# Two mixture-of-experts layers on one core: register loads moved behind a matmul, router scores with the gate weights stationary, a routing chain reordered, and a key tile written by DMA

## The chip, the cores and the metric

The kernel runs on 1 core of one Trainium2 chip. The metric is the device time of one execution in microseconds. Each TensorE figure below is for that core alone; no other core works at the same time.

## The reference

Two layers work on x, 1024 tokens (2 sequences of 512) of 256 channels. Each layer takes a layernorm of x and adds an attention and a mixture of experts, both of the same normalised input:

```python
xn = layernorm(x)
x = x + attention_0(xn) + experts_0(xn)
xn = layernorm(x)
x = x + attention_1(xn) + experts_1(xn)
```

Attention 0 is causal softmax attention with 16 query heads of 16 channels and 4 key heads. Attention 1 is linear attention over 16 heads with the feature map elu + 1. A router gives each token its experts:

```python
logits = xn @ gate.T
topv, topi = top_k(logits, K)          # layer 0: K = 4 of E = 16, hidden 448
weight = softmax(topv)                 # layer 1: K = 2 of E = 8, hidden 128, softmax over all 8
y = sum over k of weight[k] * down[e](silu(gate[e](xn)) * up[e](xn)),  e = topi[k]
```

Layer 1 also has one shared expert that every token passes through.

## The kernel before, in words

**The engines' programs.** The kernel is written engine by engine: `sync` (SP, which issues the large DMAs), `gpsimd` (constants and the gathers and scatters of rows), `scalar`, `vector` and `tensor`. Each engine runs its own list in order, and semaphores (`wait_ge`, `then_inc`) tie the lists together. An instruction that waits holds up everything behind it on its engine.

**Preamble of layer 0.** After the layernorm (lines 711 to 735) TensorE transposes xn into xT (`transpose_x`, 1050), ScalarE and VectorE copy it out of PSUM (556, 737), and `logits` (1060) multiplies xT, as the stationary operand, with the gate weights of 16 columns: 16 matmuls in 32 passes. VectorE then runs `choose` (742): it copies the logits, finds the best eight per token with their indices, compares the indices with a row of numbers (`onehot`), adds up `member` (which experts a token goes to) and `earlier` (running sums of member over the eight token tiles, seven adds that depend on each other), and norms the weights. `ranks` (1067) turns member and earlier, with two matmuls, into a rank of each token within its expert. `first_slots` (781) and `pair_slots` (796) make a slot in the sorted order for each pair of token and expert, `tile_experts` (803) makes a table `tab` that tells for each of the 47 tiles of 128 rows which expert it belongs to and which slot of the weight ring that expert lies in, `split_slots` (819) splits each slot into tile and row, and `place_ids` (827 on VectorE, 1077 on TensorE) builds one-hot matrices and multiplies them, four times, until every slot knows its token. `integer_ids` (843) makes the integer lists with which GpSimd gathers rows.

Between these steps TensorE makes the keys and queries of attention 0: the k projection (1139), four blocks `q_block` (1142), v (1173), and `select` (1149), which spreads heads to the partition layout of the scores by multiplying with 0/1 matrices `sel`. ScalarE writes the selected keys to `ka` and the queries to `qa` (583). Keys and queries are split into a high and a low part; VectorE makes the low part (`low_part`, 893). Odd heads need the keys in partitions 64 to 127, with zeros in the others: GpSimd copies the upper half of `ka` to a second tile `kup`, and zeroes the rest of both (540 to 544).

**The loop of layer 0.** `mixed_steps` (78) writes out by hand one list of steps that all engines follow: for each of the 47 tiles the steps rows, gate, up, hidden, down and turn, with score, probability, causal and value steps of the attention strewn in between. On TensorE a tile is: `gate` (its rows against the gate half of the expert's weights, 4 passes), the transposes of the next rows, `up` (4 passes), `down` of the tile before (8 passes) and `turn` (4 transposes). The expert differs from tile to tile, so TensorE reads the ring slot from `tab` into a register (`value_load`) and uses it in the address. It does so here:

```python
if kind == "gate":
    slot = slot_of(m, t)
    loaded = nc.tensor.value_load(m.tab[0:1, 1, t:t + 1], min_val=32, max_val=32 * m.E)
    pe.wait_ge(m.w_loaded, loaded)
...
elif kind == "down":
    slot_d = slot_of(m, t)
```

SP loads expert weights into a ring of three: the first three at the start, each other one when the tiles of the expert three before are done (`other_experts`, 428, which first waits for `tab`).

**Layer 1.** The results of the experts come back, are weighted and added, and attention 0 is projected and added (702). Then come layernorm, transposes, logits and choose as before, with 8 experts and 2 choices. TensorE makes q (1331), ranks, k and v (1339), the shared expert (1320), the product of keys and values (1350), the placements (1353), the second half of the shared expert, and then the attention products (1362), which wait for `sh_sb`, the shared expert's hidden product on VectorE (1011 to 1018). VectorE does routing steps between the eight key features (984 to 1008). At the end `light_tiles` (1100) runs 23 tiles with all expert weights in SBUF.

## Time and profile before

| | |
|---|---|
| runs shown | 578.86, 576.79, 578.72 us; median 578.72 us |
| profiled execution | 579.69 us, its span 577.7 us |
| mean granted TensorE clock | 0.943 of full speed |
| TensorE matmul busy | 507.4 us, 88% of the span |
| VectorE, ScalarE, GpSimd busy | 298.3, 184.2 and 155.3 us |
| DMA | 56.92 MB, mean 99 GB/s |

The span runs from the first to the last instruction; some 2.0 us lie around it. Busy times don't add up to the span, since engines work side by side. The preamble of layer 0 ends at about 69 us, the loop of tiles at about 418 us, and layer 1 begins with its layernorm at about 446 us. PEclk in a row is the clock that was granted to TensorE, as a part of 2.4 GHz: 0.50 is 1.2 GHz.

### The profile page before, as it was taken

Reading aid. Unit: us, or ns where it says so; the run is one execution under the profiler, and the core shown is the slowest. Engines: PE = TensorE matmul, PEld = TensorE weight load, DVE = VectorE, ACT = ScalarE, POOL = GpSimd, SP = SyncE. Lnnn points to the kernel's source line nnn. Section 1 sums busy time; section 2 is a strip of 40 time slices with the busy share of each in tenths; the row PEclk is TensorE's granted clock in tenths of the full one; section 3 lists DMA queues with packets and bytes.
Section 4 is the critical chain, followed back from the end, with each engine's and each line's share of the span. In section 5 each row is a group of like instructions: output and inputs, shape, how many; then the busy total and the mean of one; then the engine's idle time right before and its main releaser. Section 6 shows DMA issues by size and latency. Waiting matters only on the chain.

```text
span 577.7 us, 8154 instructions
## 1 busy us (share of the span) xinstructions
PE 507.4 (88%) x2333; PEld 332.7 (58%) x2333; DVE 298.3 (52%) x933; ACT 184.2 (32%) x430; POOL 155.3 (27%) x172
## 2 busy tenths in 40 slices
PE   2998789899999999999999999999968599889970
PEld 2645356566666566666666665666626544678850
DVE  6789134444444445454445444453359657724545
ACT  1143312122333423333334334333342145104420
POOL 6022313223222222232222222211200000576550
PEclk9989679999999999999999999999976889999995
DMA  8610103422343224313413311110062620243226
GB/s 282 210 61 0 47 18 134 141 76 96 134 137 129 90 78 137 125 45 125 135 39 133 130 39 34 37 28 21 20 228 85 235 72 0 65 106 87 83 83 218
DMA packets 23000, 56.92 MB, mean 99 GB/s; under 512 B 4592, under 2 KB 11120, under 8 KB 22960
## 3 DMA queue, kind: packets, MB, share of 16 engines
q1 hardware_dynamic: 15760, 37.78, 19.4%
q0 software_dynamic: 6720, 18.36, 10.7%
q8 instruction: 23, 0.38, 0.3%
q10 hardware_dynamic: 480, 0.26, 0.2%
q14 instruction: 17, 0.14, 0.1%
HBM read 43.93 MB, written 12.45 MB: 98 GB/s over the span
## 4 chain that ended last, share of the span: by engine, by line
PE 80%; DVE 12%; issue 4%; DMA 2%; ACT 1%; POOL 0%; SPq 0%; DVEq 0%; POOLq 0%; ACTq 0%
PE ps L1223 26%; PE ps L1241 15%; PE ps L1232 4%; PE ps L1284 3%; PE ps L1110 3%; PE ps L1255 3%; PE ps L1274 3%; PE ps L1339 2%; DVE acc L881 2%; PE ps L1063 2%; PE ps L1209 2%; PE ps L1124 2%; PE ps L1331 2%; PE ps L1385 1%; PE ps L1056 1%
## 5 line engine op out<-in xcount | busy, mean ns | idle before, releaser
L1223 PE MATMUL ps<-m0wug,xgT 128*128 x376 | 165.2, 563 | 9.6 <-issue 9.1
L945 DVE CUSTOM_DVE_ANT_0 xT<-ps,mask_qk 128x128 f32<-128x128 f32 (+3 forms) x128 | 62.3, 487 | 107.4 <-PE ps L1255 107.3
L536 POOL DMA_INDIRECT m0y<-vf,m0dest x47 | 49.8, 1059 | 188.8 <-DVE vf L938 188.8
L1223 PEld LDWEIGHTS ps<-m0wug,xgT 128*128 128x128 f32 x376 | 66.7, 194 | 55.4 <-issue 54.1
L648 ACT ACTIVATE pT<-ps 128x512 f32<-128x512 f32 (+3 forms) x128 | 56.0, 442 | 125.8 <-PE ps L1274 125.7
L1241 PE MATMUL ps<-m0wd,hT 112*128 x376 | 91.2, 385 | 2.0 <-issue 1.8
L1241 PEld LDWEIGHTS ps<-m0wd,hT 112*128 112x128 f32 x376 | 68.4, 189 | 18.7 <-issue 10.1
L522 POOL DMA_INDIRECT xg<-m0x,m0ids x47 | 45.6, 969 | 87.6 <-PE ps L1209 74.8
L621 ACT ACTIVATE work<-ps 128x448 f32<-128x448 f32 x47 | 25.6, 545 | 62.4 <-PE ps L1223 62.4
L938 DVE COPY vf<-ps 128x256 f32<-128x256 f32 x47 | 20.0, 425 | 49.4 <-PE ps L1241 49.4
L626 ACT COPY hT<-ps 112x512 f32<-112x512 f32 x47 | 27.5, 586 | 52.6 <-PE ps L1232 52.0
L522 POOL DMA_INDIRECT later<-m1x,m1ids x23 | 21.8, 948 | 83.1 <-DVE m1ids L849 76.4
L932 DVE SCALAR_TENSOR_TENSOR work<-work,ps 128x448 f32<-128x448 f32 x47 | 29.2, 622 | 25.7 <-DVE work L927 13.2
L1274 PE MATMUL ps<-qa,kup 128*128 128x512 f32 (+3 forms) x64 | 32.1, 502 | 1.0 <-ACT pT L648 0.9
L1274 PE MATMUL ps<-qa,ka 128*128 128x512 f32 (+3 forms) x64 | 32.3, 505 | 0.5 <-ACT pT L648 0.5
L927 DVE SCALAR_TENSOR_TENSOR work<-work,ps 128x448 f32<-128x448 f32 x47 | 28.9, 615 | 5.2 <-ACT work L621 5.2
L568 ACT COPY xgT<-ps 128x256 f32<-128x256 f32 x70 | 25.8, 369 | 15.1 <-PE ps L1097 14.4
L1232 PE MATMUL ps<-ident,work 128*112 128x128 f32 x188 | 28.5, 274 | 0.0
L1284 PE MATMUL ps<-pT,vaug 128*32 128x512 f32 (+3 forms) x256 | 25.0, 463 | 2.7 <-DVE pT L973 2.7
L536 POOL DMA_INDIRECT m1y<-vf,m1dest x23 | 22.3, 971 | 15.9 <-DVE vf L873 15.9
L1209 PEld LDWEIGHTS ps<-ident,xg 128*128 128x128 f32 x94 | 13.6, 145 | 21.6 <-issue 21.6
L1255 PE MATMUL ps<-ka,qa 128*128 128x128 f32 (+1 forms) x64 | 23.3, 365 | 1.0 <-DVE rowmax L945 1.0
(247 smaller groups left out, 693.9 us busy)
## 6 DMA issues: line engine op xcount, KB each, us to landing
m0wug<-in_wug SPq DMA_DIRECT2D x16, 896.0 KB, 4.9
m0wd<-in_wd SPq DMA_DIRECT2D x16, 448.0 KB, 6.0
m0wug<-m0y SPq DMA_DIRECT2D x8, 512.0 KB, 4.4
m0wug<-in_wug SPq DMA_DIRECT2D x1, 2048.0 KB, 9.5
pT<-m1y SPq DMA_DIRECT2D x8, 256.0 KB, 4.8
acc<-in_x SPq DMA_DIRECT2D x2, 512.0 KB, 4.2
m0x<-xn SPq DMA_DIRECT2D x1, 1024.0 KB, 8.8
m1x<-xn SPq DMA_DIRECT2D x1, 1024.0 KB, 4.7
```

The lines of the kernel that those rows point to most:

```text
L522: pool.indirect_dma_start(out=target, out_offset=None, in_=m.x_dram, in_offset=bass.IndirectOffsetOnAxis(ap=m.ids[:, n:n + 1], axis=0)).th ...
L536: pool.indirect_dma_start(out=m.y_dram, out_offset=bass.IndirectOffsetOnAxis(ap=m.dest[:, n:n + 1], axis=0), in_=ysb[:, n % YBUF, :], in_o ...
L648: nc.scalar.activation(pT[:, kb % 2, j, kb * P:S], ps[:, 1 + n % 2, kb * P:S], ACT.Exp).then_inc(p_sb, 1)
L927: nc.vector.scalar_tensor_tensor(out=ga[:, t % 2, :], in0=th[:, t % 2, :], scalar=1.0, in1=ps[:, 4, 0:m.H], op0=ALU.add, op1=ALU.mult).the ...
L932: nc.vector.scalar_tensor_tensor(out=hh[:, t % 2, :], in0=ga[:, t % 2, :], scalar=0.5, in1=ps[:, 5, 0:m.H], op0=ALU.mult, op1=ALU.mult).th ...
L945: nc.vector.tensor_tensor_reduce(xT[:, 0, 0:L], ps[:, 0, 0:L], mask_qk[:, S - L:S], 1.0, NEG, ALU.add, ALU.max, rowmax[:, g, i:i + 1]).the ...
L1223: last = mm_(ps[:, bank, 0:m.H], xgT[:, t % 2, c, :], m.wug[:, bass.ds(slot, 1), c, part, :].rearrange("p a n -> p (a n)"), start=c == 0, ...
L1232: last = nc.tensor.transpose(ps[0:m.HP, 7, b * P:(b + 1) * P], hh[:, t % 2, b * m.HP:(b + 1) * m.HP], ident[:])
L1241: last = mm_(ps[:, 6, 0:D], hT[0:m.HP, t % 2, b, :], m.wd[:, bass.ds(slot_d, 1), b, :].rearrange("p a n -> p (a n)"), start=b == 0, stop=b ...
L1255: mm_(ps[:, 0, 0:L], qa[:, h // 2, q0:q0 + P], keys[:, kv, b * S:b * S + L], start=True, stop=True).then_inc(s_ps, 1)
L1274: mm_(ps[:, 1 + n % 2, kt * P:S], keys[:, kv, k0:k0 + P], qa[:, h // 2, k0:(b + 1) * S], start=True, stop=True).then_inc(st_ps, 1)
L1284: last = mm_(ps[32 * j:32 * j + 32, 3, kb * P:S], vaug[:, b * TPS + kb, kv, :], pT[:, kb % 2, j, kb * P:S], start=kb == 0, stop=kb == TPS ...
```

## The change

Five things change.

1. **Register loads.** The two loads that a tile needs (ring slot and count of loaded weights) are made one tile ahead, directly behind the up matmuls of the tile before, and those of tile 0 ahead of the loop. The down step uses the slot that its gate step had, so its own load goes.
2. **Router scores.** `logits` has the gate weights stationary and streams xT, 512 tokens at a time: 8 passes of 512 columns for scores that lie turned (experts by tokens) in PSUM banks 6 and 7. ScalarE copies the first half, VectorE the second, to SBUF (`turned`), and eight transposes bring them to the old layout. Each half waits for its own half of xT, where all waited for both.
3. **Routing chain.** `member` is one reduce (layer 0) or one add (layer 1). `earlier` goes; `ranks` makes the running sums on TensorE with ten narrow matmuls in place of two. In layer 0 `ranks` stands behind q block 0, where it stood behind q block 1. `tile_experts` and the norming of the weights (`weigh`) move behind the placements: in layer 0 behind low_part(5) and ahead of the copy of v, in layer 1 behind `integer_ids` and ahead of the shared expert's products. TensorE waits for `tab` ahead of each loop of tiles, where it waited ahead of the first placement.
4. **Key tiles.** The selection of keys fills partitions 0 to 63 of `ka` only and leaves zeros above. SP copies them by one DMA of 1 MB to partitions 64 to 127 of `kup`, behind the store of xn and ahead of the loads of the other experts. GpSimd's copy and second memset go.
5. **The memset** of the lower half of `kup` goes from the end of GpSimd's constants to their front.

```diff
@@ vector: choose
+                dve.wait_ge(turned_ps, 2 * n + 2)
+                nc.vector.tensor_copy(turned[0:E, S:2 * S], ps[0:E, 7, :]).then_inc(turned_dve, 1)
...
-                link(nc.vector.memset(m.earlier[:, 0, :], 0.0))
-                for t in range(NT - 1):
-                    link(nc.vector.tensor_tensor(m.earlier[:, t + 1, :], m.earlier[:, t, :], m.member[:, t, :], ALU.add))
...
+                        nc.vector.tensor_reduce(m.member[:], m.onehot[:].rearrange("p k t e -> p t e k"), AX.X,
+                                                ALU.add).then_inc(m.member_ready, 1)
@@ vector: layer 0
             choose(m0)
             for n in range(NB):
                 low_part(n)
-            for part in range(3):
-                slots(m0, part)
+            first_slots(m0)
+            pair_slots(m0)
             split_slots(m0)
...
             low_part(4)
             low_part(5)
+            tile_experts(m0)
+            weigh(m0)
             dve.wait_ge(v_ps, 1)
@@ vector: layer 1
-            slots(m1, 2)
+            split_slots(m1)
             key_features(4)
-            split_slots(m1)
+            place_ids(m1, 0)
             key_features(5)
-            place_ids(m1, 0)
             key_features(6)
+            place_ids(m1, 1)
             key_features(7)
-            place_ids(m1, 1)
             integer_ids(m1)
+            tile_experts(m1)
+            weigh(m1)
@@ scalar
+            def turn_logits(m, n):
+                act.wait_ge(turned_ps, 2 * n + 1)
+                nc.scalar.copy(turned[0:m.E, 0:S], ps[0:m.E, 6, :]).then_inc(turned_act, 1)
...
             evacuate_xT(0)
+            turn_logits(m0, 0)
             route_exp(m0)
@@ tensor: logits
+            def logits(m, n):
+                for half in range(2):
+                    pe.wait_ge(xT_act, 2 * n + half + 1)
+                    pe.wait_ge(xT_dve, 2 * n + half + 1)
+                    for c in range(CC):
+                        last = mm_(ps[0:m.E, 6 + half, :], m.gate[:, c, :], xT[:, c, half * S:(half + 1) * S],
+                                   start=c == 0, stop=c == CC - 1)
+                    last.then_inc(turned_ps, 1)
                 for t in range(NT):
-                    for c in range(CC):
-                        last = mm_(ps[:, 4, t * m.E:(t + 1) * m.E], xT[:, c, t * P:(t + 1) * P], m.gate[:, c, :],
-                                   start=c == 0, stop=c == CC - 1)
+                    if t % TPS == 0:
+                        pe.wait_ge((turned_act, turned_dve)[t // TPS], n + 1)
+                    last = nc.tensor.transpose(ps[:, 4, t * m.E:(t + 1) * m.E], turned[0:m.E, t * P:(t + 1) * P], ident[0:m.E, 0:m.E])
                 last.then_inc(m.lg_ps, 1)
@@ tensor: ranks
+                mm_(ps[:, 4, 0:E], before[:], m.member[:, 0, :], start=True, stop=False, skip_group_check=True)
+                for t in range(NT):
+                    mm_(ps[:, 4, (t + 1) * E:(NT + 1) * E].rearrange("p (a e) -> p a e", e=E), onesb[:],
+                        m.member[:, t:t + 1, :].to_broadcast([P, NT - t, E]), start=t == 0, stop=False, skip_group_check=True)
+                mm_(ps[:, 4, E:NT * E], before[:], m.member[:, 1:NT, :].rearrange("p t e -> p (t e)"), start=False, stop=True,
+                    skip_group_check=True).then_inc(m.rank_ps, 1)
@@ tensor: layer 0
             q_block(0)
+            ranks(m0)
             q_block(1)
-            ranks(m0)
...
+            def look_up(t):
+                if t < m0.tiles:
+                    slots[t] = slot_of(m0, t)
+                    loads[t] = nc.tensor.value_load(m0.tab[0:1, 1, t:t + 1], min_val=32, max_val=32 * m0.E)
+            look_up(0)
...
-                        slot = slot_of(m, t)
-                        loaded = nc.tensor.value_load(m.tab[0:1, 1, t:t + 1], min_val=32, max_val=32 * m.E)
-                        pe.wait_ge(m.w_loaded, loaded)
+                        pe.wait_ge(m.w_loaded, loads.pop(t))
...
+                    if kind == "up":
+                        look_up(t + 1)
...
-                    slot_d = slot_of(m, t)
+                    slot_d = slots.pop(t)
@@ sync
             store_xn(m0, 0)
+            sp.wait_ge(qk_in, 4 * NB)
+            sp.dma_start(kup[64:P].bitcast(F32), ka[0:64].bitcast(F32)).then_inc(kup_ready, 16)
             other_experts(m0)
@@ gpsimd
+            pool.memset(kup[0:64].bitcast(F32), 0.0).then_inc(kup_ready, 1)
             pool.memset(ident[:], 0.0).then_inc(pool_c, 1)
...
-            pool.memset(kup[0:64].bitcast(F32), 0.0).then_inc(kup_ready, 1)
-            pool.wait_ge(qk_in, 4 * NB)
-            pool.tensor_copy(kup[64:P], ka[64:P].bitcast(F32)).then_inc(kup_ready, 1)
-            pool.wait_ge(kup_ready, 2)
-            pool.memset(ka[64:P].bitcast(F32), 0.0).then_inc(kup_ready, 1)
-            pool.wait_ge(kup_ready, 3)
```

## Rows read from the trace of the kernel before

**Rows 1.** The page, chain that ended last: share of the span by engine.

```profile
PE 80%; DVE 12%; issue 4%; DMA 2%; ACT 1%; POOL 0%; SPq 0%; DVEq 0%; POOLq 0%; ACTq 0%
```

**Rows 2.** Windows: stretch, its length, busy us (instructions) by engine, PEclk, DMA share, GB/s.

```profile
69.00:418.00 349.00, 334.37 (x1530) 215.30 (x1530) 158.20 (x471) 114.01 (x260) 89.80 (x89) 0.99 0.27 86
```

**Rows 3.** Waits of TensorE: who for whom, us in total, times, longest.

```profile
PE ps L1223 <- issue: 9.1, 16, 1.5
...
PE ps L1241 <- issue: 1.8, 5, 0.6
```

**Rows 4.** Timeline, TensorE: start, us, engine, line, op, out<-in, count [idle before].

```profile
69.27 3.35 PE L1223 MATMUL ps<-m0wug,xgT 128*128 x4 [1.51 <-issue]
...
230.05 1.77 PE L1223 MATMUL ps<-m0wug,xgT 128*128 x4 [0.93 <-issue]
```

**Rows 5.** Timeline, all engines, the preamble.

```profile
6.08 3.50 POOL L540 MEMSET kup<- 64x4096 f32 x1
...
8.21 1.41 DVE L723 TENSOR_SCALAR rstd<-mv 128x8 f32<-128x8 f32 x1
...
15.98 6.98 PE L1063 MATMUL ps<-m0gate,xT 128*128 128x16 f32 x32 [0.83 <-ACT xT L559]
...
22.89 5.92 PE L1139 MATMUL ps<-xT,wk 128*64 128x512 f32 x8
...
27.76 1.37 DVE L766 TENSOR_TENSOR m0earlier<-m0earlier,m0member 128x16 bf16<-128x16 bf16 x7
...
28.74 3.70 PE L1145 MATMUL ps<-xT,wqo 128*128 128x512 f32 x8
...
32.49 1.21 PE L1160 MATMUL ps<-hl,sel 64*128 64x512 f32 x4
...
36.08 0.92 DVE L806 TENSOR_TENSOR work<-m0cnt,iota_p 1x752 f32<-1x752 f32 x1
...
39.74 3.59 POOL L542 CAST kup<-ka 64x4096 fp32r<-64x4096 f32 x1 [30.15 <-ACT ka L590]
...
39.90 3.49 DVE L825 CAST m0splitf<-m0split 128x64 f32<-128x64 int32 x1
...
48.97 0.56 PE L1084 MATMUL ps<-work 128*128 128x47 bf16 x16
...
56.78 0.57 PE L1084 MATMUL ps<-work 128*128 128x47 bf16 x16 [1.51 <-DVE work L840]
...
59.22 7.31 PE L1160 MATMUL ps<-hl,sel 128*128 128x512 f32 x16 [1.86 <-issue]
...
66.56 0.59 ACT L594 CAST qa<-ps 128x512 fp32r<-128x512 f32 x1 [0.23 <-PE ps L1160]
```

**Rows 6.** The page, DMA issues: line, engine, op, count, KB each, us to landing.

```profile
m0x<-xn SPq DMA_DIRECT2D x1, 1024.0 KB, 8.8
```

**Rows 7.** Timeline, all engines, the second layer up to its attention product.

```profile
458.58 4.77 PE L1063 MATMUL ps<-m1gate,xT 128*128 128x8 f32 x32 [0.88 <-DVE xT L740]
...
463.20 9.40 PE L1331 MATMUL ps<-xT,wq 128*128 128x512 f32 x16
...
468.13 0.21 DVE L772 TENSOR_REDUCE m1wsum<-m1weight 128x8 f32<-128x64 f32 x1
...
481.13 0.33 DVE L806 TENSOR_TENSOR work<-m1cnt,iota_p 1x184 f32<-1x184 f32 x1
...
483.26 0.18 DVE L817 TENSOR_TENSOR m1tab<-work,m1tile_e 1x23 int32<-1x23 f32 x1
...
498.68 2.60 PE L1362 MATMUL ps<-oT,pT 128*128 128x136 f32 x20 [0.88 <-DVE wqo L1017]
```

**Rows 8.** Windows of 1 us behind the second layernorm; PEclk is the granted TensorE clock.

```profile
456.00:457.00 1.00, 1.00 (x6) 1.00 (x6) 0.81 (x2) 0.59 (x1) 0.00 (x0) 0.50 0.00 0
458.00:459.00 1.00, 0.42 (x4) 0.45 (x5) 0.43 (x1) 0.98 (x2) 0.00 (x0) 1.00 1.00 350
461.00:462.00 1.00, 1.00 (x7) 1.00 (x6) 0.00 (x0) 0.00 (x0) 0.00 (x0) 0.50 0.06 5
```

More of the change, by code:

```diff
@@ L487, in _ @@
             for n, (rows_of, step) in enumerate(((slice(0, 2), HD), (slice(2, 3), HD), (slice(0, 3, 2), 0), (slice(1, 2), 0))):
-                columns = code[:, n, :].rearrange("p (s r d) -> p s r d", s=2, r=4)[:, :, rows_of, :]
-                pool.iota(columns, [[step, 2], [0, columns.shape[2]], [1, HD]], base=0, channel_multiplier=0,
+                halves = 2 if n < 2 else 1
+                columns = code[:, n, :].rearrange("p (s r d) -> p s r d", s=2, r=4)[:, 0:halves, rows_of, :]
+                pool.iota(columns, [[step, halves], [0, columns.shape[2]], [1, HD]], base=0, channel_multiplier=0,
                           allow_small_or_imprecise_dtypes=True).then_inc(const, 1)
@@ L760, in choose, with weigh @@
                 link(last)
-                link(nc.vector.tensor_tensor(m.member[:], m.onehot[:, 0], m.onehot[:, 1], ALU.add))
-                for k in range(2, K):
-                    link(nc.vector.tensor_tensor(m.member[:], m.member[:], m.onehot[:, k], ALU.add))
-                link(nc.vector.memset(m.earlier[:, 0, :], 0.0))
-                for t in range(NT - 1):
-                    link(nc.vector.tensor_tensor(m.earlier[:, t + 1, :], m.earlier[:, t, :], m.member[:, t, :], ALU.add))
-                nc.vector.tensor_tensor(m.earlier[:, NT, :], m.earlier[:, NT - 1, :], m.member[:, NT - 1, :],
-                                        ALU.add).then_inc(m.member_ready, 1)
+                if K == 2:
+                    nc.vector.tensor_tensor(m.member[:], m.onehot[:, 0], m.onehot[:, 1], ALU.add).then_inc(m.member_ready, 1)
+                else:
+                    with nc.allow_low_precision("counts of 0 and 1"):
+                        nc.vector.tensor_reduce(m.member[:], m.onehot[:].rearrange("p k t e -> p t e k"), AX.X,
+                                                ALU.add).then_inc(m.member_ready, 1)
+            def weigh(m):
+                K, E = m.K, m.E
                 dve.wait_ge(m.ex_out, 1)
@@ L1070, in ranks @@
                 pe.wait_ge(m.member_ready, 1)
-                n = NT * m.E
-                mm_(ps[:, 4, 0:n + m.E], onesb[:], m.earlier[:].rearrange("p t e -> p (t e)"), start=True, stop=False,
-                    skip_group_check=True)
-                mm_(ps[:, 4, 0:n], before[:], m.member[:].rearrange("p t e -> p (t e)"), start=False, stop=True,
+                E = m.E
+                mm_(ps[:, 4, 0:E], before[:], m.member[:, 0, :], start=True, stop=False, skip_group_check=True)
[3 more added lines that the diff above has]
+                mm_(ps[:, 4, E:NT * E], before[:], m.member[:, 1:NT, :].rearrange("p t e -> p (t e)"), start=False, stop=True,
                     skip_group_check=True).then_inc(m.rank_ps, 1)
             def place_ids(m, k):
-                if k == 0:
-                    pe.wait_ge(m.tab_ready, 1)
                 pe.wait_ge(m.hot_ready, k + 1)
@@ L1323, in _ @@
             transpose_x(1)
-            pe.wait_ge(xT_act, 4)
-            pe.wait_ge(xT_dve, 4)
-            logits(m1)
+            logits(m1, 1)
             pe.wait_ge(w_in1, 48)
```

25 lines of the change are left out of this document (14 added, 11 removed).

## The prediction, made before the changed kernel was run

> **What bounds the kernel now.** I read the chain of waits first: four fifths of it is TensorE's own work, an eighth is VectorE's and 4% is "issue", time in which an engine waited for nothing that the profile shows [rows 1]. Then the busy time by stage: over the 349 us of the loop of tiles TensorE is busy for 334.4, so 14.6 us is the most that removing its gaps can give there [rows 2]. Then the waits, which say in front of what it idles: 9.1 us of "issue" in 16 waits ahead of gate matmuls and 1.8 in 5 ahead of down matmuls [rows 3]. The timeline shows why. Ahead of a gate stand two register loads, ahead of a down one, and a queue that holds little work then runs dry: 0.93 us at one gate, 1.51 at the first [rows 4]. Outside the loop I read the timeline of the preamble [rows 5] and of the second layer [rows 7].
>
> **Preamble, up to the first gate.** The path to the first gate is: logits, k, first q blocks, selects, other q blocks and v, placements, selects 4 and 5, first rows [rows 5].
>
> Start. GpSimd's memset of kup goes from the end of its constants to their front. Beside it the small tensor_scalar of line 723 took 1.41 us, and it ended as a 3.5 us memset ended; the copy on line 825, beside the 3.59 us copy on GpSimd, took 3.49 us for 64 columns [rows 5]. So VectorE is held there. The constants now fill the same time, so the gain lies between 0 and 1.2 us; nothing shows which end is nearer, and I take half, 0.6. The Trainium skill (SBUF — State Buffer, section "Who interferes with whom") says that whoever comes first holds the shared port for one whole instruction. By that rule VectorE would wait for one short constant instead of one long memset; the gain would be about 1.1 and the sum below 0.5 us lower.
>
> Logits. 32 narrow passes took 6.98 us from 15.98 on. Now there are 8 passes of 512 columns, at the 0.74 us of k's passes (5.92 / 8) 5.9 us; a copy of the second half (0.6, as line 594, and a hop of 0.1); and four of the eight transposes after it (0.22 each, like the narrow passes). That makes 7.5 us, begun at about 14.8: 0.6 by the start above and 0.6 because each half now waits for its own half of xT only. Logits are there at 22.3 instead of 22.96: -0.6. ScalarE's copy of the first half stands ahead of the exponentials and the casts of k, and runs while TensorE is at the second half.
>
> k. Its passes of 512 columns took 0.74 us on average, those of q right after them 3.70 / 8 = 0.46 [rows 5]; I read the first as mostly at the lower of the two clocks. Before, 16 narrow products came ahead of k; now 6 us of full streams do, so I let the rise come before k: 8 x 0.28 = -2.2. If it doesn't, 0.
>
> Routing. The seven dependent adds (1.37 us) and three member operations become one reduce, at most 0.92 us (the 752-element row of line 806). The ranks cost ten narrow matmuls instead of two, +0.3. They stand behind q block 0 now, which ends at 22.3 + 3.7 + 1.9 = 27.9; member is due some 4.5 us behind the logits, at 26.8. Covered by 1 us; if that cover goes, q block 1 stands behind the wait and the delay passes on.
>
> So the first select goes from 32.49 to 30.0, and the stretch from there to the first placement at 48.97, TensorE's own work, moves with it: -2.5.
>
> Placements. VectorE gets ahead: tile_experts leaves the chain (36.08 to 39.90), the copy of line 825 falls from 3.49 to about 0.2, and low_part(3), paced by the selects, is due near 38. The last placement waited 1.51 us for VectorE [rows 5]; about 0.3 stays, as the two one-hot buffers still turn around: -1.2.
>
> What is moved behind. On VectorE tile_experts (3.6), weigh (0.6) and the copy of v (0.7) now stand behind low_part(5) and ahead of TensorE's loop. Beside them run selects 4 and 5, 7.31 us plus a last cast of 0.59 [rows 5]: 4.9 under 7.9, cost 0; were that cover gone it would be up to 3. SP's new wait for the keys and its 1 MB DMA stand ahead of all loads of experts 3 to 15 and of the results; the one other transfer of 1 MB in this stage took 8.8 us [rows 6]. From the last key near 37 it lands by 46, and is needed at the loop near 63; the first expert load behind it waits for a tile to be done anyway. Cost 0. GpSimd's copy and second memset vanish; nothing waited for them but the loop.
>
> First gate: its two loads now run under the selects: of the 1.51 us idle I take 0.9, since the copy of the rows stays. Sum of the preamble: -2.5 - 1.2 - 0.9 = **-4.6**, from -1.5 (clock doesn't rise earlier) to -8 (also the later q blocks at the higher clock).
>
> **The loop.** Per tile three register loads become two, both behind the up matmuls. What covers them is up itself: four passes of the gate's shape, which took 1.77 us there, against 0.93 us for a pair of loads that nothing covered [rows 4]. Gates: 9.1 - 1.51 (counted above) = 7.6 us; downs 1.8: together 9.4 [rows 3]. Behind the loads in the queue stand the next probability and score matmuls, the down and the turn; ScalarE and VectorE wait for these, and they can come late only if up doesn't cover. What is late next is the turn, which waits for VectorE's hidden product, and rowmax ahead of "neg". So I take **-8.0**; -3 if most gaps come back there, -11 if TensorE's weight loads also start earlier.
>
> **Second layer.** Logits: 4.77 us plus 0.88 of waiting for xT, 5.65 [rows 7]. After: 8 x 0.46 = 3.7, a copy 0.7, four transposes 0.6: 5.0, -0.65. q took 9.40 us for 16 passes; at 0.46 throughout 7.4, -2.0. Ranks +0.3: TensorE comes 2.35 earlier to the shared expert. But tile_experts (481.13 to 483.44, 2.3 us, which ran between key features under TensorE's work) and weigh (3 operations of 0.2) now stand between the ids and the products of lines 1013 and 1017; for the last of these TensorE waited 0.88 us before 498.68, with nothing else to do [rows 7]. All of it is exposed: +2.9. Net **+0.6**, from 0 to +2.9 (q at the lower clock).
>
> Whether q keeps the higher clock: the granted clock rose from 0.50 to 1.00 between 456 and 459, while transposes were all that TensorE had done since 449; it was back at 0.50 at 461, behind the narrow logits [rows 8]. So transposes bring the higher clock and narrow products lose it; the change replaces the narrow ones by full streams. The Trainium skill (TensorE: Matmul & The Clock Gate, section "Part 4: PE-mode transpose") says that a transpose does not count as busy in the same way. By that the transposes behind the logits would let the clock fall, q would stay at 9.40, and the sum would be 2 us worse; this trace speaks against it, so the case keeps a smaller chance.
>
> **Sum.** -4.6 - 8.0 + 0.6 = -12.0. The profiled execution took 579.7 (span 577.7 and 2.0 around it), 1.0 above the median of the three runs, 578.7. Against its own time that is 567.7; the forecast for the median is **566.7 us**.
>
> **Rivals.**
> A, the loop's gaps move: TensorE waits at the turn or at rowmax instead. For it: some gaps in [rows 4] follow a late turn; against it: VectorE is busy for 158 of 349 us [rows 2]. Gain 3 instead of 8: 571.7.
> B, the clock: the new wait between logits and transposes, or the transposes, keep k and q at the lower clock, +2.2 +2.0: 570.9. Rows 8 speak against it, the late rise in the preamble for it.
> C, both: 575.9, which is no change.
> D, slower: the register loads are not covered. If the sequencer reaches them only when up has left the queue, each tile shows the pair of loads behind up: 47 x 0.93 = +44 us, 566.7 + 44 = 610. It decides from 0.32 us a tile on (47 x 0.32 = 15, the gain and 0.5%). Against it: only 16 of 47 gates show a gap today, so the loads do run beside queued matmuls [rows 3].
>
> **How the numbers follow.** Forecast 0.60, A 0.14, B 0.14, C 0.07, D 0.05. A measurement of this kernel tells 0.5%, 2.9 us, from no change. Faster: forecast, A and B, 0.88; same: C, 0.07; slower: D, 0.05. The range takes in A and B; below, the better ends of preamble and loop together give -3.4 - 3 = 560.3. Above I stop short of C: 560.5 to 573.5.
>
> **What would show it.** Right: no "issue" idle ahead of gate and down; the copy of line 825 at 0.2; first gate near 64.5; q of the second layer in about 7.4 us; TensorE idle for some 3 us ahead of its first attention product there, behind tile_experts. Wrong: a gap of about 1 us behind every up (D); idle ahead of the turns (A); k at 0.74 a pass (B); a loop start that waits for tile_experts or the key DMA.

## The result and the profile after

The changed kernel takes 548.6 us (median of 4, 548.17 to 550.87); its ratio to the kernel before is 0.952 (95% interval 0.948 to 0.956). The forecast was 566.7, with 560.5 as the low end: the direction is right, the size is not. The profiled execution's span fell from 577.7 to 546.2 us. That is 31.5 us, where the sum had 12.0.

The starts of TensorE's stages in the two timelines say where the 31.5 us lie (each row is the time from one start to the next, after minus before):

| stretch | forecast, us | measured, us |
|---|---|---|
| launch to first transposes | -0.6 | -1.23 (11.51 to 10.28) |
| transposes to k | 0 | -2.68 (11.38 to 8.70) |
| k to first select | -1.9 | -1.96 (9.60 to 7.64) |
| first select to first placement | 0 | -0.93 (16.48 to 15.55) |
| placements, up to select 4 | -1.2 | -1.56 (10.25 to 8.69) |
| selects 4 and 5, to the end of the last cast | 0 | -1.83 (7.93 to 6.10) |
| last cast to first gate | -0.9 | +0.73 (2.12 to 2.85) |
| first gate to second turn | 0 | -4.27 (16.82 to 12.55) |
| second to last (47th) turn | -8.0 | **-18.02** (326.49 to 308.47) |
| last turn to second layer | 0 | -0.12 |
| second layer to the end | +0.6 | +0.37 (123.60 to 123.97) |

Some 2 us of the second row are not the change: the profiled execution of the kernel before was slow there. Two runs below with the same preamble start k 8.98 and 9.24 us behind the first transposes, not 11.38.

**The page of after** still puts four fifths of the chain on TensorE; "issue" is halved against [rows 1].

```profile
PE 80%; DVE 13%; issue 2%; DMA 2%; ACT 2%; POOL 0%; SPq 0%; DVEq 0%; POOLq 0%; ACTq 0%
```

Its two costliest TensorE groups of the loop, gate and up (L1250) and down (L1270), show that nothing waits for issue there any more: the last column is idle time ahead of the group, and the 9.1 and 1.8 us of [rows 3] are gone. Of what is left, outside the loop, three waits of TensorE bear on the change: the attention product for VectorE, and the first rows (L1237) and select 4 (L1177) for "issue".

```profile
L1250 PE MATMUL ps<-m0wug,xgT 128*128 x376 | 159.6, 547 | 0.7 <-ACT xgT L573 0.7
...
L1270 PE MATMUL ps<-m0wd,hT 112*128 x376 | 90.1, 382 | 0.0
```

```profile
PE ps L1389 <- DVE wqo L1027: 4.0, 1, 4.0
...
PE ps L1237 <- issue: 2.4, 1, 2.4
PE ps L1177 <- issue: 1.9, 1, 1.9
```

**The loop, from the second to the last turn**, as one window of each kernel (columns as in [rows 2]); before:

```profile
86.09:412.58 326.49, 314.88 (x1461) 203.94 (x1460) 151.69 (x453) 109.39 (x248) 86.17 (x85) 1.00 0.28 91
```

And after:

```profile
72.36:380.83 308.47, 305.88 (x1462) 203.33 (x1461) 151.63 (x453) 109.39 (x248) 85.91 (x85) 1.00 0.30 96
```

The same matmuls, within one record, at the same granted clock of 1.00. Idle TensorE time fell from 11.6 to 2.6 us, which is the 9 us that the forecast's 9.4 of gaps was made of. But the *busy* time of the same work fell by 9.0 us as well. So half of the stall stood in the profile as busy time. A single gate shows how. Before:

```profile
92.20 0.60 PE L1232 MATMUL ps<-ident,work 128*112 128x128 f32 x4
93.32 1.01 PE L1223 MATMUL ps<-m0wug,xgT 128*128 x2 [0.52 <-issue]
```

After:

```profile
84.16 0.60 PE L1261 MATMUL ps<-ident,work 128*112 128x128 f32 x4
84.59 1.67 PE L1250 MATMUL ps<-m0wug,xgT 128*128 x4
```

Start to start, the gate follows the turn by 1.12 us before and by 0.43 after: 0.69 lost, with 0.52 shown as idle. The matmuls' ends are modelled; the turn's 0.60 reaches beyond the point where the gate can start, and a stall under that shows as none. Summed over the loop, start to start, the 45 steps from turn to gate went from 30.7 to 19.9 us, the 45 steps to down from 17.9 to 14.4, and the 44 from gate to the next rows (each gate's own four passes) from 68.9 to 66.3. The 45 from up to what follows it, where the loads now stand, grew from 53.2 to 53.7 only.

**The preamble of after** (all engines; answers to [rows 5]):

```profile
8.14 0.17 DVE L730 TENSOR_SCALAR rstd<-mv 128x8 f32<-128x8 f32 x1
...
10.28 3.26 PE L1066 MATMUL ps<-ident,xn 128*128 128x128 f32 x16 [10.28 <-DVE xn L741]
...
14.15 3.59 PE L1076 MATMUL ps<-xT,m0gate 128*16 128x512 f32 x8 [0.61 <-ACT xT L560]
...
18.98 3.65 PE L1156 MATMUL ps<-xT,wk 128*64 128x512 f32 x8
...
22.73 1.04 DVE L775 TENSOR_REDUCE m0member<-m0onehot 128x128 bf16<-128x512 f32 x1
...
26.62 1.19 PE L1177 MATMUL ps<-hl,sel 64*128 64x512 f32 x4
...
28.85 0.20 DVE L832 CAST m0splitf<-m0split 128x64 f32<-128x64 int32 x1
...
42.17 0.56 PE L1103 MATMUL ps<-work 128*128 128x47 bf16 x16
...
50.86 1.16 PE L1177 MATMUL ps<-hl,sel 128*128 128x512 f32 x4 [1.86 <-issue]
...
55.85 0.69 DVE L927 COPY vaug<-ps 128x512 f32<-128x512 f32 x1
55.89 1.07 ACT L599 CAST qa<-ps 128x512 fp32r<-128x512 f32 x2 [0.34 <-PE ps L1177]
58.70 0.43 PE L1237 MATMUL ps<-ident,xg 128*128 128x128 f32 x2 [2.37 <-issue]
...
59.81 0.64 PE L1250 MATMUL ps<-m0wug,xgT 128*128 x1 [0.67 <-ACT xgT L573]
```

The small tensor_scalar takes 0.17 us, the wide scores 0.45 a pass, k 0.46 a pass, the cast of line 832 (825 before) 0.20. VectorE is done with tile_experts, weigh and v at 56.54, just ahead of the last cast at 56.96. The first rows then wait 2.37 us for "issue".

**The first two tiles** (columns as in [rows 2], TensorE alone; PEclk is the third number from the end). Before:

```profile
73.00:75.00 2.00, 2.00 (x5) 0.50 0.05 10
...
77.00:80.00 3.00, 2.25 (x7) 0.78 0.00 0
```

And after:

```profile
62.00:64.00 2.00, 2.00 (x6) 0.50 0.03 4
...
66.00:72.00 6.00, 5.78 (x24) 1.00 0.08 22
```

**The second layer** (TensorE; answers to [rows 7] and, for the windows below it, to [rows 8]):

```profile
425.54 3.82 PE L1076 MATMUL ps<-xT,m1gate 128*8 128x512 f32 x8
...
430.13 0.41 PE L1082 MATMUL ps<-ident,work 8*128 8x8 f32 x4 [0.42 <-DVE work L754]
430.47 7.13 PE L1358 MATMUL ps<-xT,wq 128*128 128x512 f32 x16
...
467.02 5.85 PE L1389 MATMUL ps<-oT,pT 128*128 128x136 f32 x32 [4.01 <-DVE wqo L1027]
```

```profile
424.00:426.00 2.00, 2.00 (x9) 0.50 0.34 121
426.00:429.00 3.00, 3.00 (x8) 1.00 0.78 269
429.00:431.00 2.00, 1.57 (x10) 1.00 0.41 82
```

q takes 7.13 us instead of 9.40, all at the higher clock, and the attention product waits 4.01 us for VectorE instead of 0.88.

### The profile page after: what moved, and what is told of

The parts are those of the page before. It is cut to its first block, busy times and chain, and to the rows that moved or that the text cites. A ratio compares the mean times of both kernels' runs of the same rounds, so it can differ in the third digit from the quotient of the medians.

```text
span 546.2 us, 7964 instructions
## 1 busy us (share of the span) xinstructions
PE 485.7 (89%) x2317; PEld 320.3 (59%) x2317; DVE 291.9 (53%) x915; ACT 184.8 (34%) x432; POOL 147.8 (27%) x170
## 4 chain that ended last, share of the span: by engine, by line
PE 80%; DVE 13%; issue 2%; DMA 2%; ACT 2%; POOL 0%; SPq 0%; DVEq 0%; POOLq 0%; ACTq 0%
PE ps L1250 26%; PE ps L1270 15%; DVE acc L888 4%; PE ps L1261 4%; PE ps L1313 4%; PE ps L1129 4%; PE ps L1284 4%; PE ps L1303 3%; PE ps L1366 3%; PE ps L1237 2%; PE ps L1143 2%; PE ps L1162 2%; PE ps L1177 1%; PE ps L1412 1%; PE ps L1358 1%
## 5 line engine op out<-in xcount | busy, mean ns | idle before, releaser
L1250 PE MATMUL ps<-m0wug,xgT 128*128 x376 | 159.6, 547 | 0.7 <-ACT xgT L573 0.7
L1270 PE MATMUL ps<-m0wd,hT 112*128 x376 | 90.1, 382 | 0.0
L1250 PEld LDWEIGHTS ps<-m0wug,xgT 128*128 128x128 f32 x376 | 65.8, 191 | 39.7 <-issue 39.0
L1270 PEld LDWEIGHTS ps<-m0wd,hT 112*128 112x128 f32 x376 | 68.9, 190 | 13.5 <-issue 5.1
L1237 PEld LDWEIGHTS ps<-ident,xg 128*128 128x128 f32 x94 | 13.3, 143 | 22.7 <-issue 22.7
L982 DVE TENSOR_TENSOR pT<-pT,causal 128x512 f32<-128x512 f32 x32 | 22.0, 687 | 4.3 <-ACT pT L654 4.3
```

The lines of the kernel that those rows point to most:

```text
L1250: last = mm_(ps[:, bank, 0:m.H], xgT[:, t % 2, c, :], m.wug[:, bass.ds(slot, 1), c, part, :].rearrange("p a n -> p (a n)"), start=c == 0, ...
L1270: last = mm_(ps[:, 6, 0:D], hT[0:m.HP, t % 2, b, :], m.wd[:, bass.ds(slot_d, 1), b, :].rearrange("p a n -> p (a n)"), start=b == 0, stop=b ...
```

## The experiments

Each ratio is to the kernel before, on the same chip, with its 95% interval. "Loop" is the time from the second to the last turn.

**All loads back; only the loads moved.** The first kernel is the changed one with its three loads back ahead of gate and down:

```
-            look_up(0)
...
-                    slot = slots[t]
                     if kind == "gate":
-                        pe.wait_ge(m.w_loaded, loads.pop(t))
+                        slot = slot_of(m, t)
+                        loaded = nc.tensor.value_load(m.tab[0:1, 1, t:t + 1], min_val=32, max_val=32 * m.E)
+                        pe.wait_ge(m.w_loaded, loaded)
...
-                    if kind == "up":
-                        look_up(t + 1)
...
-                    slot_d = slots.pop(t)
+                    slot_d = slot_of(m, t)
```

> The changed kernel with the register loads back ahead of gate and down. Theory H (a load costs more than the idle that the profile shows, since a matmul's displayed end lies behind the moment at which the next could start): the loop loses the 18 us that it gained between the second turn and the last, so about 548.6 + 18 = 567, and the first gate comes some 1 us earlier, as the first pair of loads leaves its head. Rival V (the loads cost the visible 9.4 us and the rest of the gain came from elsewhere): about 558.

The second is the kernel before with that part of the change alone.

> The kernel before with the register loads moved and nothing else. Theory H: 578.7 - 18 = 561, with a distance from the second turn to the last of 308.5 us, as in the changed kernel (326.5 before). Rival V: about 569, a distance of 317. The clock in the first two tiles can add up to 3 us to either.

Loads back: 566.2 us, 0.979 (0.973 to 0.985), loop 326.92. Loads alone: 556.6, 0.963 (0.958 to 0.969), loop 308.53. So the whole gain of the loop, 18 us, is the register loads, and nothing else of the change touches it. In both, theory H's figure for the loop came and rival V's did not. Theory H's other figures were less good: the second run is 4.4 us below its 561, and with the loads back the first gate comes at 60.02, not 1 us earlier than 59.81. Of the change's 4.8%, the loads alone bring 3.7.

**The load ahead of down alone.** The kernel before; down takes the slot that its gate loaded:

```
-                        slot = slot_of(m, t)
+                        slot = slots[t] = slot_of(m, t)
...
-                    slot_d = slot_of(m, t)
+                    slot_d = slots.pop(t)
```

> The kernel before with the load ahead of down taken away (the slot is kept from its gate), the two at the gate left. Start to start, the steps next to a down gave 4.6 us of the 18. Theory H: about 574 and 4 to 5 us off the distance between second and last turn. Rival V: the visible 1.8 us, 577.

573.5 us, 0.994 (0.989 to 0.999); loop 325.03, 1.5 us less. Theory H's 574 for the whole came, but not the 4 to 5 us of the loop that it took from the steps next to a down; the 1.8 us of visible idle [rows 3] came near, but not as the price of this load. The steps to down fell by the full 3.5 us, from 17.9 to 14.4 as in the changed kernel, while the steps from turn to gate grew from 30.7 to 33.5: most of the stall that was taken away at down came back at the gate's pair. With the load ahead of down gone, that pair costs 16.5 of the 18 us, against 7.6 shown.

**One, two and three loads ahead of the gate.** Five kernels, all from the changed one. The first puts the pair back at its place ahead of the gate, but loads what the tile after the next needs:

```
             look_up(0)
+            look_up(1)
...
-                    if kind == "up":
-                        look_up(t + 1)
                 elif kind == "turn":
...
                     last.then_inc(m.h_ps, 1)
+                    look_up(t + 2)
```

> Both loads stand directly ahead of the gate again, where they stood before the change, but for the tile after the next: nothing that follows them directly uses the value. Theory P (a load stops TensorE's queue at the place where it stands, whoever reads the value): from the second to the last turn 320 to 327 us, as with the loads back in their old form (326.92), the whole 559 to 566. Rival D (what costs is that the gate's address and its wait need a value just loaded; a load whose value is read a tile later costs nothing): 308 to 309 us, the whole 548 to 549.

The next two put back one load each, that of the count that the gate waits for, and that of the slot:

```
                     slot = slots[t]
                     if kind == "gate":
-                        pe.wait_ge(m.w_loaded, loads.pop(t))
+                        loaded = nc.tensor.value_load(m.tab[0:1, 1, t:t + 1], min_val=32, max_val=32 * m.E)
+                        pe.wait_ge(m.w_loaded, loaded)
```

> The load of the slot stays behind up; the load of the count that the gate waits for goes back ahead of the gate, one load instead of two. Theory P (each load stops the queue for its own time): about half of the pair's 16.5 us, 315 to 319 us from the second to the last turn, the whole 555 to 558. Rival F (the first load pays for the stop, the second rides along): 323 to 326, the whole 562 to 565. Rival Z (one load costs what the load ahead of down cost, 1.5): 309.5 to 311, the whole 549 to 551.

> The reverse of the run with the count's load alone: the slot's load, from which the gate's weights are addressed, goes back ahead of the gate; the count's stays behind up. Theory S2 (the first load in a row is nearly covered by the matmuls queued ahead of it, the second is not): 310 to 311 us from the second to the last turn, as with the count alone (310.42), the whole 549 to 551. Rival A2 (the slot's load is the dear one, as the address needs it): 323 to 325, the whole 562 to 565.

The fourth splits the pair, the slot's load ahead of turn and the count's behind it; the fifth adds a third load, whose value nothing reads, to the pair:

```
                     if kind == "gate":
+                        nc.tensor.value_load(m.tab[0:1, 2, t:t + 1], min_val=0, max_val=m.ring - 1)
+                        slot = slots[t] = slot_of(m, t)
+                        loaded = nc.tensor.value_load(m.tab[0:1, 1, t:t + 1], min_val=32, max_val=32 * m.E)
```

> The two loads for the gate, both between the tiles, but apart: the slot's ahead of turn, the count's behind it, directly ahead of the gate. Theory S2 (each is covered by the matmuls queued ahead of it): 310 to 313 us from the second to the last turn, the whole 549 to 552. Rival N (the number of loads around turn counts, as turn's four short transposes cover little): 320 to 325, the whole 559 to 565.

> Three loads in a row ahead of the gate: the pair and one more of the slot, whose value nobody reads; none ahead of down. Theory S2 (what the matmuls queued ahead don't cover is paid): one load 310.42, two 324.68, so the third costs as much as the second, 0.31 us a tile: 338 to 341 us from the second to the last turn, the whole 576 to 580. Rival O (a stop is paid once, however many loads stand in it): 324 to 327, the whole 562 to 566.

| loads around the turn | loop, us | over none, per tile (46) | whole, us | ratio (interval) |
|---|---|---|---|---|
| none (the change) | 308.47 | | 548.6 | 0.952 (0.948 to 0.956) |
| one, count | 310.42 | 0.04 | 549.7 | 0.951 (0.948 to 0.955) |
| one, slot | 310.51 | 0.04 | 550.2 | 0.956 (0.950 to 0.961) |
| two, for a later tile | 324.68 | 0.35 | 567.6 | 0.982 (0.978 to 0.985) |
| two, apart | 324.97 | 0.36 | 564.2 | 0.979 (0.974 to 0.985) |
| three | 350.16 | 0.91 | 594.3 | 1.031 (1.025 to 1.037) |

The timeline of the kernel that loads for a later tile has the gate 1.16 us behind the turn, although this gate's address and count were loaded a tile ago:

```profile
85.89 0.60 PE L1260 MATMUL ps<-ident,work 128*112 128x128 f32 x4
87.05 1.77 PE L1251 MATMUL ps<-m0wug,xgT 128*128 x4 [0.55 <-issue]
```

With three loads the gate is 1.70 us behind the turn, and the idle time at last shows, in 39 waits instead of 16 (timeline, then waits):

```profile
91.78 0.60 PE L1253 MATMUL ps<-ident,work 128*112 128x128 f32 x4
93.48 1.76 PE L1244 MATMUL ps<-m0wug,xgT 128*128 x4 [1.10 <-issue]
```

```profile
PE ps L1244 <- issue: 34.3, 39, 2.0
```

What follows. It is the place that costs, not the use of the value (rival D of the first of these runs fell), and neither load is special (rival A2 fell). One load costs a tenth of what two do, where theory P of the second run had half (315 to 319) and its rival Z came (309.5 to 311). Standing apart helps nothing while only the turn's four short transposes lie between (theory S2 fell there, its rival N held). The price is steep rather than even: the first load costs 0.04 us a tile, the second 0.31, the third 0.55; for three, both the 338 to 341 us of S2 and the 324 to 327 of its rival O were too low.

What a load costs where nothing covers it shows ahead of the loop, where the first rows stand behind tile 0's loads. They wait 0.83 us for "issue" with no load there, 1.68 with one, 2.37 with two (shown above) and 3.63 with four, some 0.7 us for each (loads back, count's load back, loads for a later tile):

```profile
PE ps L1227 <- issue: 0.8, 1, 0.8
```

```profile
PE ps L1235 <- issue: 1.7, 1, 1.7
```

```profile
PE ps L1238 <- issue: 3.6, 1, 3.6
```

That fits a queue that runs some time ahead of the array, a lead that one load nearly fits in and that two and three use up, so that the third, at 0.55, comes near the full price; the lead itself was not measured. Behind up two loads cost 0.5 us in the whole loop (the steps above).

**The scores.** The changed kernel with the router scores of before (32 narrow products with the tokens stationary), in both layers:

```
-                        last = mm_(ps[0:m.E, 6 + half, :], m.gate[:, c, :], xT[:, c, half * S:(half + 1) * S],
+                        last = mm_(ps[:, 4, t * m.E:(t + 1) * m.E], xT[:, c, t * P:(t + 1) * P], m.gate[:, c, :],
```

> The changed kernel with the router scores of before: xT stationary, 16 and 8 columns streamed, no copies and no transposes of scores. Theory C (narrow products lose the higher clock, streams keep it): in layer 1 the q projection goes from 7.1 back to about 9.4 us and the logits from 4.4 to about 5, +3 us; in the preamble the logits end 3 us later and k takes 5.9 instead of 3.65 us, +5 to the first gate; together about 557. Rival P (the clock in both places is a matter of when the run begins, not of what the engine does): no more than the 2 us by which the scores are shorter, 550 to 551.

554.6 us, 0.961 (0.954 to 0.967), between the two forecasts: some 6 us of the gain are the scores. k starts at the same time as in the changed kernel (18.97 and 18.98), but takes 6.52 us, and q of the second layer 8.93 (timeline, then windows; the granted clock is the third number from the end):

```profile
18.97 6.52 PE L1145 MATMUL ps<-xT,wk 128*64 128x512 f32 x8
...
434.13 8.93 PE L1349 MATMUL ps<-xT,wq 128*128 128x512 f32 x16
```

```profile
15.00:19.00 4.00, 4.00 (x33) 0.87 0.65 215
19.00:22.00 3.00, 3.00 (x5) 0.50 0.60 175
...
428.00:431.00 3.00, 3.00 (x16) 0.50 0.36 115
```

Behind the narrow products the granted clock is at 0.50, the lower level; behind the wide ones it stays at 1.00 in both layers. The two kernels with only loads changed, whose preamble is that of before, show the same fall at 18 to 19 us, and k in 6.1 and 5.8 us. So theory C held for the clock, and its rival, by which the clock is a matter of when a run begins, fell. The other runs bear it out: in all twelve kernels with wide scores k takes 3.65 us and q of the second layer 7.13; in all four with narrow ones k takes 5.78 to 6.52 and q 8.93 to 9.71.

The scores don't bring the start of k nearer, as the 18.97 shows. That k starts so late in [rows 5] is that one execution: in the two kernels with only loads changed the narrow products take 4.57 and 4.88 us, not 6.98, though the code is the same. (The kernel with all three loads moved:)

```profile
15.98 4.57 PE L1063 MATMUL ps<-m0gate,xT 128*128 128x16 f32 x32 [0.83 <-ACT xT L559]
20.48 6.10 PE L1139 MATMUL ps<-xT,wk 128*64 128x512 f32 x8
```

**GpSimd's memset and copies.** First the memset of kup alone back behind the constants:

```
-            pool.memset(kup[0:64].bitcast(F32), 0.0).then_inc(kup_ready, 1)
...
+            pool.memset(kup[0:64].bitcast(F32), 0.0).then_inc(kup_ready, 1)
             move_rows(m0, 2, XBUF)
```

> The memset of half the key tile goes from the head of GpSimd's constants to their end, ahead of the gathers. Theory W (by the change's trace, where the first tensor_scalar took 0.17 us beside the constants instead of 1.41 beside the memset): the memset beside it was the cost, so the first transposes stay at 10.3 us, and the memset now runs later beside another of VectorE's operations that it holds: the whole 548 to 551. Rival K (the memset at the head keeps GpSimd's constants off the first tensor_scalar; with it gone from there one of the constants holds it): first transposes at 11.2 to 11.6, the whole 549 to 551.

549.0 us, 0.951 (0.947 to 0.954), which is the changed kernel's time within the interval. The first transposes start at 11.34 instead of 10.28: theory W, which expected them at 10.3, fell on that, and rival K's number came, though not by its mechanism: it is the memset itself that stands beside the same operation again. (GpSimd, then VectorE:)

```profile
5.92 3.50 POOL L546 MEMSET kup<- 64x4096 f32 x1
```

```profile
8.10 1.35 DVE L730 TENSOR_SCALAR rstd<-mv 128x8 f32<-128x8 f32 x1
```

So the memset's place is worth 1.1 us at the first transposes. By the first gate the kernel is 2.6 us behind the changed one, mostly since the granted clock also fell to 0.50 in its selects, from 52.6 to 56.0. Its shorter stretch behind the last turn (39.9 against 41.4) gives part of that back: there the changed kernel was granted 0.50 from 388.5 to 391.9, and this one 1.00. Why the clock falls at these places stays open.

Then GpSimd copies the keys and clears the old place, as before the change, in place of the DMA:

```
-            sp.dma_start(kup[64:P].bitcast(F32), ka[0:64].bitcast(F32)).then_inc(kup_ready, 16)
...
+            pool.tensor_copy(kup[64:P], ka[64:P].bitcast(F32)).then_inc(kup_ready, 1)
+            pool.memset(ka[64:P].bitcast(F32), 0.0).then_inc(kup_ready, 1)
```

> The changed kernel with the upper keys copied and zeroed by GpSimd as before, in place of the DMA. Theory S (VectorE has 5 us of slack now, since its placements wait for TensorE): one-operand VectorE work beside GpSimd's two 3.5 us operations is held as before, the first gate comes 0 to 1 us later, 548.6 to 549.6. Rival G (taking GpSimd off was what brought the preamble's gain): 3 us or more, 552.

553.8 us, 0.964 (0.958 to 0.970), first gate at 63.46, 3.65 later; theory S, with 0 to 1, fell, and the rival that gave 3 or more held. The lines of GpSimd and VectorE show two operations of VectorE beside it that take 0.54 and 0.42 us in the changed kernel:

```profile
34.43 3.60 POOL L546 CAST kup<-ka 64x4096 fp32r<-64x4096 f32 x1 [24.84 <-ACT ka L598]
...
35.50 2.94 DVE L845 TENSOR_TENSOR work<-m0splitf,iota_p 128x376 f32<-128x376 f32 x1
38.09 3.51 POOL L548 MEMSET ka<- 64x4096 f32 x1
38.47 3.34 DVE L847 TENSOR_SCALAR work<-work,tokid 128x376 bf16<-128x376 f32 x1
```

Both end within 0.5 us of the end of GpSimd's instruction. So a long GpSimd instruction here holds VectorE's operation beside it to its own end. TensorE then waits 1.43 us for the first placement, and its placements run at a granted 0.50 from 43.2 to 50.0, where the changed kernel has 1.00. The DMA that spares this landed 6.7 us behind its issue at 34.2 and cost nothing; with the clock behind it, it is worth 3.7 us to the first gate. Of this the forecast had the cast of line 825 only.

**Where the table stands.** tile_experts of the first layer back in the routing chain:

```
             pair_slots(m0)
+            tile_experts(m0)
             split_slots(m0)
...
-            tile_experts(m0)
             weigh(m0)
```

> The changed kernel with tile_experts of layer 0 back in its old place, between pair_slots and split_slots. Theory S (VectorE waited 5 us for the low parts there, so the table fitted): the first gate comes no later, 548 to 549, and the table is ready early. Rival G (taking it out of the chain brought 3.6 us): 552.

548.5 us, 0.956 (0.950 to 0.962), first gate at 59.83 as in the changed kernel: taking it out of the chain brought nothing, as theory S had it: VectorE waited 1.72 and 3.25 us for ScalarE's high parts of the first two query blocks right behind that place.

In the second layer, tile_experts and weigh behind the division of the attention instead of ahead of it:

```
             integer_ids(m1)
-            tile_experts(m1)
-            weigh(m1)
...
+            tile_experts(m1)
+            weigh(m1)
             for i in range(NT // 2):
                 dve.wait_ge(wo1_ps, i + 1)
```

> The changed kernel with tile_experts and weigh of layer 1 moved behind the division of the attention, where VectorE waits for the output projection. Theory T (these 3 us stand on the path ahead of the first attention product): TensorE's 4.0 us of waiting there falls to the 0.9 us of the kernel before, 3.1 us off the changed kernel's 548.6, 545.5. Rival (the wait moves to another place, such as the light tiles, which need the table): no change.

544.5 us, 0.948 (0.942 to 0.953). As a whole it can't be told from the changed kernel by these intervals, but the attention product waits 0.88 us again instead of 4.01, and comes 3.1 us sooner behind the keys and values, as theory T had it:

```profile
462.41 2.60 PE L1389 MATMUL ps<-oT,pT 128*128 128x136 f32 x20 [0.88 <-DVE wqo L1025]
```

**The best version** adds to this the first look-up directly behind the table, ahead of TensorE's other waits for the loop:

```
+            pe.wait_ge(m0.tab_ready, 1)
+            look_up(0)
             pe.wait_ge(v_sb, 1)
```

> As the run before this one, and TensorE reads the two registers of tile 0 as soon as the table is there, ahead of its waits for the last queries and v. In the changed kernel 1.7 us passed between the last query's cast (56.96) and the first rows (58.70). Theory: these go too, 1.5 us below the run before this one, about 544. Rival (the rows wait for something else, the gather or v): the same as the run before.

541.2 us, 0.943 (0.937 to 0.949), ahead of both kernels, and 3.3 us below the run before it, where theory had 1.5. The first rows no longer wait for issue:

```profile
57.16 0.41 PE L1237 MATMUL ps<-ident,xg 128*128 128x128 f32 x2 [1.03 <-ACT qa L599]
```

The first gate comes 1.0 us earlier than with the late table alone, and the first two tiles take 10.87 us instead of 12.55, since their passes run at 0.44 us from the first gate on (1.77 for four) and the granted clock stays at 1.00 from 50 to 70 us.

## Why the prediction was wrong

**The step that failed is the loop's term, -8.0, which measured -18.0.** The mechanism was right: the loads ahead of gate and down stop TensorE's queue, and behind up they cost next to nothing, 0.5 us. The size was taken from the idle time that the waits show [rows 3] as if that were all of the stall. Of the idle, 9 us did go. As much again was counted as busy, since matmul ends are modelled and a stall that begins under a modelled end shows as none. That only 16 of 47 gates show a gap, which the forecast read against rival D, was therefore no sign that the other 31 pairs were covered: a pair costs 0.35 us a tile on average. The 0.93 us that the forecast took for a pair that nothing covers was too low as well: ahead of the loop a pair adds 1.5 (2.37 against 0.83). The bound of -11 allowed for a little more than the visible gaps, and fell with them. "What is late next" cost nothing: no wait at the turns took the place of the gaps (rival A).

**The first two tiles, -4.3, were no term at all.** Before, TensorE was granted 0.50 there from 68.5 to 75.3 us and again from 78.7 to 82.1; in the changed kernel only from 60.8 to 64.2. The kernel before with nothing but the loads moved takes 12.55 us too; the changed kernel with the loads back takes 13.75, with a low clock from 61.0 to 64.5 only. So some 1.2 us are the loads' own stops, and some 3 come of the clock, which before stayed low twice as long and fell a second time. The idle time ahead of the first gate alone does not set it, as TensorE idles 2.3 us there before and 3.0 after (0.83 and 1.51 against 2.37 and 0.67). Without any fall, as in the best version, the two tiles take 10.87. The forecast counted in what the loads cost at the first gate, but not what the clock costs behind it; what decides how long it stays low is not shown.

**The preamble, -4.6, measured -9.5, outside its own bounds of -1.5 to -8.** Without the 2.1 to 2.4 us that are the profiled execution of the kernel before (see the logits), it would lie inside them. By its steps:

- Start, -0.6 of a range to -1.2: the upper end came, -1.23. The half was a choice without a row. The rule of the Trainium skill (SBUF — State Buffer, section "Who interferes with whom"), by which one whole instruction holds the port, gave 1.1, and the trace agrees: 0.17 us beside GpSimd's short constants, 1.35 to 1.41 beside the memset.
- Logits: priced at 0.74 a pass from k's average, they took 0.45, the pace of the higher clock: the low pace of k was read as the clock that every launch starts on. But this is not where most of the 2.68 us up to k come from. With the preamble of before, k starts 8.98 and 9.24 us behind the first transposes in two runs, and 11.38 in the execution that was profiled before: 2.1 to 2.4 us are that execution. The changed kernel with narrow scores has k at 18.97, as with the wide ones.
- k, -2.2 and ranks +0.3: -1.96 together. Right in size, and right that the scores ahead of k decide. But the clock did not rise sooner, as the forecast had it. It did not fall: it was granted 1.00 from 14 to 30 us, where with narrow scores it fell at 18.0. When it falls there differs from execution to execution: the runs with the preamble of before start k at 20.48 and 20.74, its own profiled execution at 22.89. That execution's rows list a granted 1.00 through its slow passes, so for it the clock is inferred from the pace alone.
- Placements, -1.2: -1.56. The cast of line 825 fell from 3.49 to 0.20 as forecast, and the wait of 1.51 us is gone. The other reason that the forecast gave, tile_experts out of the chain, brought nothing, as the run with the table in its old place shows. Selects 4 and 5 gave 1.83 us more: before, they ran at a granted 0.62, behind TensorE's two waits of 1.51 and 1.86 us [rows 5]; after, behind one of 1.86, at 1.00. The forecast had no term for that, and part of it may be chance: with the memset late, the clock falls there behind one wait too.
- What is moved behind: the cover held, by 0.4 us. tile_experts, weigh and v end at 56.54, the last cast at 56.96. The key DMA cost nothing. The member reduce took 1.04 us, above the bound of 0.92, and stayed covered.
- First gate's loads, -0.9: +0.73. The look-up stands behind five waits, the last of which come with the last cast, so the loads did not run under the selects; the early look-up does.

**The second layer, +0.6, measured +0.37**, and part by part: up to q -0.86 for -0.65; q -2.27 for -2.0; the ranks +0.20 for +0.3; from there to the attention product +3.14 for +2.9. The clock's reasoning held in what it forecast: no fall behind the wide scores and the four small transposes, q at 1.00 throughout. The Trainium skill (TensorE: Matmul & The Clock Gate, section "Part 4: PE-mode transpose") has transposes not count as busy in the same way; q at 9.40, which the forecast worked out from that, did not come, so the few transposes here did no harm. But the half of the argument that transposes alone *bring* the clock is not settled: before, it rose behind them [rows 8]; with the old scores in the changed kernel the same transposes were followed by 0.50.

Of the rivals, A, B and D fell, and C with A and B. None of them lay on the side where the result was.

## What to carry to other kernels

Price a stall of TensorE by starts, not by idle time: take the start-to-start distance of the same two steps where the suspected instruction is absent. Then check it on the whole loop, as a stall that is gone at one place can come back at the next (3.5 us at down, of which 1.5 stayed). Putting the instruction in once more gives too high a price: here the third load cost more than the first two. One register load between two short groups was nearly free here, the second and third were not, and two behind up's four streaming passes cost 0.01 us a tile. And when a change removes idle time ahead of a stage, ask what clock the stage was granted behind it, as that can be worth more than the idle time itself.

## What the runs showed of the hardware that was not expected

- The price of register loads on TensorE's queue rises with their number at one place: 0.04, 0.31 and 0.55 us a tile for the first, second and third. For two it is the same whether the values are needed at once or a tile later. Where nothing covered them, ahead of the loop, they cost some 0.7 us each.
- Half of an 18 us stall stood in the profile as busy TensorE time (314.88 us against 305.88 for the same matmuls at the same granted clock).
- Narrow products of 16 columns kept TensorE busy and still ended at a granted 0.50, in three runs (fall at 18.0 to 18.6 us); streams of 512 columns in the same place stayed at 1.00.
- A tensor_tensor of two SBUF inputs took 2.94 us instead of 0.54 beside a GpSimd copy, and a tensor_scalar 3.34 instead of 0.42 beside a GpSimd memset.
